# Residual addition and copy moved into the next round, mask constants set later, and the decay's products stacked along the partitions

### What does this kernel compute?

```python
def _gla(x, wq, wk, wv, wg1, bg1, wg2, bg2, wog, bog, wo):
    ...
    gate_hidden = _silu(xb @ wg1.T + bg1)                                   # 16 columns
    alpha = jax.nn.sigmoid((gate_hidden @ wg2.T + bg2) / GATE_TEMP)...      # the decay, 256 columns
    ...
    def step(S, qkva):
        q_t, k_t, v_t, a_t = qkva
        S = a_t[..., None] * S + k_t[..., :, None] * v_t[..., None, :]
        o_t = jnp.einsum('bhk,bhkv->bhv', q_t, S)
        return (S, o_t)
    ...
x = x + attn_out                                                            # the residual addition
normed = _rmsnorm(x, scale2)
ffn = _silu(normed @ w_gate.T) * (normed @ w_up.T) @ w_down.T
x = x + ffn
```

### What does the change do?

1. The name o.x (the residual addition) leaves the end of its round and stands in the next one, behind g.u0; z.y (the copy to y) moves from behind g.T to behind o.mean. The three order lists are changed throughout with it.
2. The initialisation on VectorE of the two sets of mask constants is split in two and set behind the first masking and the first transposes of part B.
3. The gate's hidden columns are made three times, at partitions 0, 32 and 64: w_g1 holds its 16 columns three times, gT is one tile with the high part in its rows 0 to 63 and the low part from row 64 on, and w_g2 holds high, low, high. The three products of the decay become one product over 128 partitions. The tiles gT and w_g2 are one instead of two each.

```diff
@@ orders
+W_STREAM.insert(W_STREAM.index("g.u1") + 1, "o.x")
-BEFORE = [(name, 0) for name in ["init", *chain(0)]]
+BEFORE = [(name, 0) for name in chain(0)]
+BEFORE.insert(1, ("init0", 0))
+BEFORE.insert(3, ("init1", 0))
...
-MERGED = ["g.T", "z.y", "rec7", "g.m0", "g.u0", "g.m1", "g.u1", "o.mean", "g.d0", "o.ln", "g.m2", "g.u2",
-        "g.d1", "g.m3", "g.u3", "o.T", "z.ln", "g.d2", "g.m4", "o.wo", "z.rms", "g.u4", "g.d3", "g.m5", "z.T", "g.u5",
-        "g.d4", "z.o0", "g.m6", "g.u6", "g.d5", "g.m7", "z.o1", "g.u7", "z.o2", "z.o3", "g.d6", "g.d7", "z.o4",
-        "g.end", "f1.ln", "z.o5", "z.o6", "z.o7", "f1.T", "og", "f1.rt", "f1.lg", "z.o8", "f1.m0c", "f1.mk", "rec0",
-        "f1.m0", "rec1", "f1.m1", "f1.d0", "rec2", "f1.m2", "f1.d1", "rec3", "f1.m3", "rec4", "f1.d2", "f1.m4",
-        "f1.d3", "rec5", "f1.m5", "rec6", "f1.d4", "f1.m6", "o.rms", "f1.d5", "f1.m7", "f1.d6", "f1.d7", "f1.end",
-        "o.x"]
...
+MERGED = ["g.T", "rec7", "g.m0", "g.u0", "o.x", "g.m1", "g.u1", "o.mean", "z.y", "g.d0", "g.m2", "o.ln",
+        "g.u2", "g.d1", "g.m3", "o.T", "g.u3", "z.ln", "g.d2", "g.m4", "o.wo", "z.rms", "g.u4", "g.d3", "g.m5", "z.T",
+        "g.u5", "g.d4", "g.m6", "g.u6", "z.o0", "g.d5", "g.m7", "g.u7", "z.o1", "z.o2", "z.o3", "g.d6", "g.d7",
+        "z.o4", "z.o5", "g.end", "z.o6", "z.o7", "f1.ln", "z.o8", "f1.T", "og", "f1.rt", "f1.lg", "f1.m0c", "f1.mk",
+        "rec0", "f1.m0", "rec1", "f1.m1", "f1.d0", "rec2", "f1.m2", "f1.d1", "rec3", "f1.m3", "f1.d2", "rec4",
+        "f1.m4", "rec5", "f1.d3", "f1.m5", "rec6", "f1.d4", "f1.m6", "o.rms", "f1.d5", "f1.m7", "f1.d6", "f1.d7",
+        "f1.end"]
...
 Z_NEXT = Z_START[1:] + steps("z.o", NOUT) + ["og"] + steps("rec", T8)[:CUT]
-Z_HERE = ["z.y"] + steps("rec", T8)[CUT:] + ["o.mean", "o.ln", "o.T", "o.wo", "o.rms", "o.x"]
+Z_HERE = ["z.y"] + steps("rec", T8)[CUT:] + ["o.mean", "o.ln", "o.T", "o.wo", "o.rms"]
 assert sorted(MERGED) == sorted(W_STREAM + Z_NEXT + Z_HERE) and sorted(FINAL) == sorted(W_STREAM + Z_HERE)
 
 
...
-    late.append((dram["wg1"].rearrange("(c p) n -> p c n", p=P), *(t[:, :, 0:NE] for t in w_g1), g1_raw[:, :, :]))
-    late.append((dram["wg2"], *(t[0:NE, :] for t in w_g2), g2_raw[:, :]))
+    thrice = [t[:, :, 0:3 * QUAD].rearrange("p c (r n) -> p c r n", n=QUAD)[:, :, :, 0:NE] for t in w_g1]
+    late.append((None, *thrice, g1_raw[:, :, :].unsqueeze(2).to_broadcast([P, NC, 3, NE])))
+    late.append((None, w_g2[:, :], w_g2[QUAD:2 * QUAD, :], g2_raw[:, :]))
+    last_loads = [(raw, src) for src, _, _, raw in late[NLATE:] if src is not None]
+    last_loads.append((g1_raw[:, :, :], dram["wg1"].rearrange("(c p) n -> p c n", p=P)))
+    for r in range(3):
+        last_loads.append((g2_raw[QUAD * r:QUAD * r + NE, :], dram["wg2"]))
+        last_loads.append((bg1[QUAD * r:QUAD * r + NE, :], dram["bg1"]))
     CENTRED = 2
...
             eng.wait_ge(late_hi, n + 1)
+            if n == len(late) - 1:
+                eng.wait_ge(late_lo, n)
+                raw, hi = g2_raw[QUAD:2 * QUAD, :], lo
             g.tensor_tensor(lo, raw, hi.bitcast(F32), ALU.subtract).then_inc(late_lo, 1)
+            if n == len(late) - 1:
+                eng.wait_ge(late_lo, n + 1)
...
-        def init(i):
-            for s in range(2):
-                link(v.memset(maskT[s][:, :], 0.0))
-                for n in range(3):
-                    v.memset(maskT[s][QUAD * (n + 1):QUAD * (n + 1) + 1, :], 1.0)
-                last = v.memset(lg[s][:, :, 0:TOPK], BIG)
-            link(last)
-            v.memset(const["tiny"][:, 0:1], 0.0).then_inc(x_out, 32)
+        def init(s):
+            link(v.memset(maskT[s][:, :], 0.0))
+            for n in range(3):
+                v.memset(maskT[s][QUAD * (n + 1):QUAD * (n + 1) + 1, :], 1.0)
+            link(v.memset(lg[s][:, :, 0:TOPK], BIG))
+            if s == 1:
+                v.memset(const["tiny"][:, 0:1], 0.0).then_inc(x_out, 32)
 
         def z_ready(i):
             eng.wait_ge(T[1]["src"], turn(FIRST - 1, 0) + 1)
-            for t in gT:
-                last = v.memset(t[:, :].bitcast(F32), 0.0)
-            link(last)
...
-            g_in = hf[0][0][0:NE, :]
-            link(v.tensor_copy(gT[0][0:NE, :], g_in))
-            v.tensor_tensor(gT[1][0:NE, :], g_in, gT[0][0:NE, :].bitcast(F32), ALU.subtract).then_inc(Z["ghs"], 1)
+            g_in, low_rows = hf[0][0], slice(2 * QUAD, P)
+            link(v.tensor_copy(gT[:, :], g_in))
+            v.tensor_tensor(gT[low_rows, :], g_in[low_rows, :], gT[low_rows, :].bitcast(F32),
+                            ALU.subtract).then_inc(Z["ghs"], 1)
...
-                ins = a.activation(hf[0][0][0:NE, :], src[0:NE, :], ACT.Silu, bias=bg1[:, :])
+                ins = a.activation(hf[0][0], src, ACT.Silu, bias=bg1[:, :])
...
-            for k, (a, b) in enumerate(PASSES):
-                last = t_.matmul(ps[:, bank, :], w_g2[a][:, c * P:(c + 1) * P], gT[b][:, :],
-                                 start=k == 0, stop=k == len(PASSES) - 1)
-            last.then_inc(Z["out"], 1)
+            t_.matmul(ps[:, bank, :], w_g2[:, c * P:(c + 1) * P], gT[:, :],
+                      start=True, stop=True).then_inc(Z["out"], 1)
```

More of the change, by code:

```diff
@@ L995 @@
         BEFORE += [(f"wt{k}", 0) for k in LATE_IN.get(_name, {}).get(_n, ())]
-OPEN = ["p1.mask", "f0.m0c", "z.ready", "f0.mk", "f0.m0", "p1.T", "f0.m1", "f0.d0", "f0.m2", "p1.wo", "p1.x",
[14 rows of a table removed]
+OPEN = ["f0.m0c", "p1.mask", "f0.mk", "z.ready", "f0.m0", "p1.T", "f0.m1", "f0.d0", "f0.m2", "p1.wo", "p1.x",
[14 rows of a table added]
 def opened(name):
@@ L1026 @@
 BEFORE += [opened(name) for name in OPEN]
-MERGED = ["g.T", "z.y", "rec7", "g.m0", "g.u0", "g.m1", "g.u1", "o.mean", "g.d0", "o.ln", "g.m2", "g.u2",
[5 rows of a table removed]
-        "o.x"]
-FINAL = ["g.T", "z.y", "rec7", "g.m0", "g.u0", "g.m1", "g.u1", "g.d0", "g.m2", "g.u2", "g.d1", "g.m3", "g.u3",
[4 rows of a table removed]
+MERGED = ["g.T", "rec7", "g.m0", "g.u0", "o.x", "g.m1", "g.u1", "o.mean", "z.y", "g.d0", "g.m2", "o.ln",
[6 rows of a table added]
+FINAL = ["g.T", "rec7", "g.m0", "g.u0", "g.m1", "o.x", "g.u1", "g.d0", "g.m2", "z.y", "g.u2", "g.d1", "g.m3",
[4 rows of a table added]
 Z_NEXT = Z_START[1:] + steps("z.o", NOUT) + ["og"] + steps("rec", T8)[:CUT]
-Z_HERE = ["z.y"] + steps("rec", T8)[CUT:] + ["o.mean", "o.ln", "o.T", "o.wo", "o.rms", "o.x"]
+Z_HERE = ["z.y"] + steps("rec", T8)[CUT:] + ["o.mean", "o.ln", "o.T", "o.wo", "o.rms"]
 assert sorted(MERGED) == sorted(W_STREAM + Z_NEXT + Z_HERE) and sorted(FINAL) == sorted(W_STREAM + Z_HERE)
@@ L1076, in block_part @@
     bg2, s1, s2 = sb("bg2", [P, NC], F32), sb("s1", [P, NC], F32), sb("s2", [P, NC], F32)
-    bg1, bog_all = sb("bg1", [NE, 1], F32), sb("bog_all", [P, D], F32)
+    bg1, bog_all = sb("bg1", [P, 1], F32), sb("bog_all", [P, D], F32)
     mu, var, rs = (sb(n, [P, NT * H], F32) for n in ("mu", "var", "rs"))
@@ L1091, in block_part @@
     prs = sb("pr", [P, NC, L], F32)
-    gT = two("gT", [P, L])
+    gT = sb("gT", [P, L], F32R)
     W["wo"] = split_home(nc, sb, "wo_b", [P, NC, D])
     w_gate, w_up, w_down, w_k, w_q, w_v, w_og, w_o = (pair for pair, _ in W.values())
-    w_g1, w_g2 = two("w_g1", [P, NC, P]), two("w_g2", [P, D])
-    g1_raw, g2_raw = sb("g1_raw", [P, NC, NE], F32), sb("g2_raw", [NE, D], F32)
+    w_g1, w_g2 = two("w_g1", [P, NC, P]), sb("w_g2", [P, D], F32R)
+    g1_raw, g2_raw = sb("g1_raw", [P, NC, NE], F32), sb("g2_raw", [P, D], F32)
     sq_rows = prs[:, :, :].rearrange("p a (b c) -> p (a b) c", c=D)
@@ L1171, in late_in @@
     def late_in(n):
-        return (late_raw, 16 * NLATE) if n < NLATE else (last_raw, 16 * (len(late) - NLATE))
-    small = [(t[:, :], dram[name]) for name, t in (("bg2", bg2), ("s1", s1), ("s2", s2), ("bg1", bg1))]
+        return (late_raw, 16 * NLATE) if n < NLATE else (last_raw, 16 * len(last_loads))
+    small = [(t[:, :], dram[name]) for name, t in (("bg2", bg2), ("s1", s1), ("s2", s2))]
     small += [(bog_all[:, :], dram["bog"].partition_broadcast(P))]
@@ L1215, in sp @@
                 eng.wait_ge(pads_cleared, 1)
-                for src, _, _, raw in late[NLATE:]:
-                    ld(raw, src, last_raw)
+                for out, in_ in last_loads:
+                    ld(out, in_, last_raw)
             if n == NGROUP - 2:
@@ L1301, in pads @@
                 g.memset(t[:, :, :].bitcast(F32), 0.0)
-            for t in w_g2:
-                last = g.memset(t[:, :].bitcast(F32), 0.0)
-            last.then_inc(pads_cleared, 1)
+            g.memset(bg1[:, :], 0.0)
+            g.memset(g2_raw[:, :], 0.0).then_inc(pads_cleared, 1)
         def bias(k, s):
@@ L1587, in gated @@
             v.tensor_copy(h[1][m % 2][0][:, :], buf).then_inc(G["hh"], 1)
-        parts = {"init": init, "z.ready": z_ready, "z.ln": z_ln, "z.rms": z_rms, "z.T": lambda i: low(z_turn(i, 0), 0, s1),
+        parts = {"z.ready": z_ready, "z.ln": z_ln, "z.rms": z_rms, "z.T": lambda i: low(z_turn(i, 0), 0, s1),
```

(1 more changed line is left out.)

### What did one profiled run look like?

How to read it: one execution, slowest core, us unless ns; L and a number is a source line. 1 busy time by engine, 2 the same in 40 slices (tenths; PEclk the granted TensorE clock), 3 DMA queues, 4 the chain that set the end, 5 groups by cost and what they waited for, 6 DMA issues and landing times.

```text
span 1743.7 us, 25260 instructions
## 1 busy us (share of the span) xinstructions
PE 1507.3 (86%) x8707; PEld 1069.4 (61%) x8756; DVE 1106.2 (63%) x2182; ACT 668.7 (38%) x927; POOL 551.5 (32%) x697
## 2 busy tenths in 40 slices
PE   4788898888988469999987898989989898998887
PEld 2333433333433158888866676868778786877666
DVE  3787786778776945555665866575755656574432
ACT  1266666566666312322234232323333342332211
POOL 5345543535632013423221421322322222232130
PEclk8699998999999869999989999999999999999997
DMA  5222222312212030110100101000010101001000
GB/s 144 49 54 63 61 56 51 68 41 64 57 42 47 8 117 25 37 49 25 44 13 25 25 1 37 1 20 17 0 36 0 36 0 36 0 0 25 1 13 12
DMA packets 56285, 60.99 MB, mean 35 GB/s; under 512 B 15637, under 2 KB 41509, under 8 KB 56221
## 3 DMA queue, kind: packets, MB, share of 16 engines
q1 hardware_dynamic: 42525, 43.85, 9.7%
q0 software_dynamic: 13408, 16.29, 4.4%
q10 hardware_dynamic: 288, 0.00, 0.0%
HBM read 25.48 MB, written 8.90 MB: 20 GB/s over the span
## 4 chain that ended last, share of the span: by engine, by line
PE 47%; issue 24%; DVE 13%; POOL 8%; ACT 5%; DMA 1%; POOLq 0%; DVEq 0%; SPq 0%; ACTq 0%
PE ps L1727 11%; PE ps L1755 8%; PE ps L810 6%; PE ps L783 4%; PE ps L797 3%; PE ps L744 3%; POOL h L1355 3%; PE ps L1738 3%; DVE mc L497 3%; POOL kT L1333 3%; PE ps L752 2%; PE ps L1713 2%; ACT pT0a L671 1%; PE ps L1767 1%; DVE race L601 1%
## 5 line engine op out<-in xcount | busy, mean ns | idle before, releaser
L497 DVE TENSOR_REDUCE mc<-ps 128x2 f32<-128x1024 f32 x256 | 306.3, 1220 | 48.1 <-PE ps L783 47.9
L1755 PE MATMUL ps<-w_hi,h 128*128 128x256 f32 x1024 | 223.3, 301 | 0.6 <-DVE h L1576 0.6
L250 POOL DMA_DIRECT2D k_st<-k_hi x256 | 123.8, 489 | 269.1 <-PE ps L797 253.8
L1636 ACT ACTIVATE h<-ps 128x512 fp32r<-128x512 f32 x128 | 76.5, 598 | 323.8 <-PE ps L1788 186.4
L1727 PE MATMUL ps<-xT_b,w_hi 128*128 128x512 f32 x512 | 173.0, 419 | 5.7 <-ACT maskT L1630 5.7
L1755 PEld LDWEIGHTS ps<-w_hi,h 128*128 128x128 f32 x1024 | 167.6, 190 | 6.1 <-DVE h L1576 4.2
L783 PE MATMUL ps<-k_st,q_st 48*128 48x512 f32 x512 | 139.1, 540 | 36.0 <-DVE mc L497 36.0
L1576 DVE SCALAR_TENSOR_TENSOR h<-ps,h 128x512 fp32r<-128x512 f32 x128 | 88.4, 691 | 117.8 <-ACT h L1636 116.3
L783 PEld LDWEIGHTS ps<-k_st,q_st 48*128 48x128 f32 x512 | 52.6, 202 | 169.3 <-DVE mc L497 83.0
L1355 POOL TENSOR_TENSOR h<-hf,h 128x512 fp32r<-128x512 f32 x64 | 82.8, 1293 | 222.6 <-DVE h L1587 222.6
L1755 PE MATMUL ps<-w_lo,h 128*128 128x256 f32 x512 | 143.6, 280 | 0.0
(11 more groups left out here) (260 smaller groups left out, 3433.5 us busy)
## 6 DMA issues: line engine op xcount, KB each, us to landing
q_st<-q_hi SPq DMA_DIRECT2D x256, 32.0 KB, 2.0
k_st<-k_hi POOLq DMA_DIRECT2D x256, 32.0 KB, 2.0
q_st<-q_lo SPq DMA_DIRECT2D x128, 32.0 KB, 2.1
k_st<-k_lo POOLq DMA_DIRECT2D x128, 32.0 KB, 2.0
x<-in_x_dram SPq DMA_DIRECT2D x8, 512.0 KB, 3.8
x_dram<-x SPq DMA_DIRECT2D x8, 512.0 KB, 2.9
yn<-x_dram SPq DMA_DIRECT2D x16, 256.0 KB, 4.4
x<-x_dram SPq DMA_DIRECT2D x16, 256.0 KB, 3.9
```

Of the source, the lines that this page charges most:

```text
L250: eng.dma_start((q_st, k_st)[which][par][64 * e + DH * r:64 * e + DH * r + DH, j, :].bitcast(F32), src[(2 * j + e) * DH:(2 * j + e + 1) * ...
L497: v.tensor_reduce(mc[par][:, qt, 2 * HU + j:MC:NPAIR], ps[:, at:at + 2, :], AX_X, ALU.max).then_inc(max_done, 1)
L1636: a.activation(h[s][m % 2][0][:, :], ps[:, RING[s] + m % 2, :], ACT.Relu).then_inc(F[s]["relu"], 1)
L1755: last = t_.matmul(ps[:, ACC[s] + t // 2, (t % 2) * D:(t % 2 + 1) * D], h[s][m % 2][a][:, t * P:(t + 1) * P], ws[k][:, m, :], start=m == 0 ...
```

### How fast was the old version?

| | us |
|---|---|
| median of 3 runs | 1740.57 (1738.17 to 1748.87) |
| the profiled execution | 1745.47 |
| its span | 1743.7 |
| TensorE (PE) busy | 1507.3 (86%) |
| VectorE (DVE) busy | 1106.2 (63%) |
| ScalarE (ACT) busy | 668.7 (38%) |
| GpSimd (POOL) busy | 551.5 (32%) |
| PE busy in 1100 to 1200 us (loop rounds) | 91.98 |
| DVE, ACT, POOL busy in the same stretch | 62.72, 33.37, 28.23 |
| mean granted clock there | 0.97 |
| granted clock from 1177.24 to 1182.00 us | 0.67 |

### What did the forecast say?

TensorE, about 92% busy in the last third's rounds, sets the time by its waits and own work. Gains of 28 + 6 + 10 + 2 = 46 us, less 6, give 40 us: 1700 us, range 1683 to 1719.

### Did it help?

The kernel now needs 2.8% less time.

The changed kernel took 1691.77 us (median of four runs, 1686.0 to 1695.6) against 1739.37 us before (four runs, 1734.83 to 1748.87): 47.6 us less, a ratio of 0.9717 with a 95% interval of 0.9665 to 0.9769. The profiled execution took 1686.0 us, the fastest of the four; its span is 1684.3 us (1743.7 before).

What follows compares the result with a forecast made beforehand.

Steps and rivals of the forecast that it cites:

- The wait at the head of the round: TensorE's wait at each round's head, 34.3 us in six rounds; moving addition and copy should remove 28 of 34 us.
- The clock behind the wait: TensorE products behind the gap ran at granted clock 0.67 against 0.97; about 1 us a round, 6 us in all, goes.
- The addition must leave the end of the round: Addition goes behind the first gate and up products, copy behind the second; together expected to remove 28 of 34 us.
- The stacked products: Decay on TensorE: 48 matmuls of 0.39 us become 16, saving 12.5 us, nearly all on the path, say 10.
- The mask constants: Initialisation moves behind the first masking: six memsets of 0.485 us and more, of which perhaps 2 us show.
- The 6 us taken off for new waits: Other engines used the gap to get ahead and the reordered recurrence may meet new waits: 6 us off the gain.
- The way to a slower time: Store not landed at the addition, later copy delays next block: seven rounds lose 4 us each, 1768 us; slower 0.03.

### Why was the prediction right in its cause, and off in the sizes of its terms?

**The main cause.** The gain comes from one instruction's place in one engine's order. The copy of the normalised input to y, 1.06 us on ScalarE, stood ahead of the first SiLU of each round and had to wait until GpSimd had added the residual, which had to wait until the store of the block before had landed; behind the copy came the SiLU's table load of 1.28 us. TensorE's second gate product waits for that SiLU, so it stood 5.5 us a round behind a DMA that it doesn't need. With the addition and the copy moved and nothing else changed the kernel took 1698.96 us against 1743.91 us before (ratio 0.9728, 0.9683 to 0.9773); with the copy alone moved it took 1694.12 us (ratio 0.9714, 0.967 to 0.9758); with both put back in the changed kernel it took 1732.13 us. The Trainium skill says in "TensorE: Matmul & The Clock Gate", "Architectural detail: the array is 16× 32×32, not 1× 128×128", that ScalarE's queue is strictly first in, first out. The trace agrees: in the kernel before ScalarE idled 6.48 us in front of the copy, and through the last 3.8 us of them the SiLU's product was already done.

**The wait at the head of the round, 28 of 34 us expected to go.** Right, and more went: all 34.3 us of the six waits at the head were gone with the move alone. In their place 4.0 us of waits for a later SiLU, behind the copy's new place, came up in five rounds; the re-sorted loop list of the changed kernel removed those.

**The clock behind the wait, 1 us a round, 6 us in all.** Right in kind, too small. In three loop rounds the same products took 279.08 us of TensorE's time before and 272.58 us with the move alone, 2.2 us a round, while the granted clock went from 0.97 to 1.00 of 2.4 GHz (from 1100 to 1200 us alone it was 0.98 before, not the 0.97 of the table). The same page of the Trainium skill, "What's actually happening", has two clocks, 1.2 GHz after idleness and 2.4 GHz when busy. By that rule the trace agrees: 0.67 behind the gap lies between one half and one. The wait and the clock together were forecast at 34 us; counted from the start of part B, the move alone shortened the kernel by 1135.8 - 1094.8 = 41.0 us.

**The addition must leave the end of the round.** The forecast took both moves as the cure. With the copy alone moved, GpSimd went on idling 94.2 us in six waits for the store, and the kernel was as fast. Leaving the addition late cost TensorE 1.9 us of short waits in five rounds. The addition's place is not part of the cause.

**The stacked products, 10 us.** This step failed in size. The 12.5 us on TensorE were right (32 products of 0.39 us), but "nearly all of it on the path" was not: with the stacked products issued three times over the kernel took 1687.93 us, no more than the changed kernel's 1691.77 us by these runs. In the traces it took 5.2 us more from the start of part B to the sixth store of an output block, behind which none of these products stands, and 3.2 us more to the end. Part of the rest turned into waits. These products alternate between two PSUM banks with ScalarE's copies of 0.60 us, and with 0.39 us of product instead of 1.2 us before the bank is needed again, TensorE waits for the copy: 2.7 us in six waits in front of the single products, none in front of the threefold ones. In three rounds these are 1.4 us of the 3.4 us that TensorE idled more with single products; the other 2.0 us stood in front of other instructions.

**The mask constants, 2 us.** Failed in size the other way: with them set first again the changed kernel took 1702.64 us, 10.9 us more. They stood in full on VectorE's way to the first masking: the first copy of a mask came 5.5 us later. The clock of the 20 us behind it was 0.88 instead of 1.00, and from there to the first store of an output block the kernel lost 4.6 us more: the products took 7.7 us longer than in a kernel with the constants set late (mean granted clock 0.96 and 0.98), and TensorE idled 3.1 us less. The trace of the kernel before had shown the six memsets at 0.485 us each, and it held the answer: in the kernel before TensorE waited 7.34 us for the masked tokens that VectorE made only behind them, in the changed one 2.21 us. The Trainium skill says in "VectorE: DVE Perf Modes", "Zero memsets can be issued as uint32 (trn2)", that a memset takes one cycle an element whatever the type. The trace agrees: 512 bf16 elements on a single partition took 0.485 us, 512 fp32 elements on each of 128 partitions took 0.485 us too, and 512 of bf16 on 128 partitions, issued as 256 of uint32, 0.272 us.

**The 6 us taken off for new waits.** The re-sorted lists did not cost but gain: with the old lists the changed kernel took 1695.99 us, and 2.5 us more from the start of part B: 5.1 us more in the opening, 0.6 us less in the five rounds and 2.0 us less behind them. The last 2.0 us cannot be put down to the lists, as the same difference stood in the kernel with threefold products, which has the new ones. The re-sorted list is not better by itself: under it with the move undone a round took 102.6 us, against 101.0 before.

**The way to a slower time** (the store not landed when GpSimd gets to the addition, 4 us a round) did not happen: no idle time for the store stands in front of the addition in the changed kernel.

So the sum of 40 us against the measured 47.6 came out near although most of its terms were off. Counted from the start of part B, the wait and its clock, set at 34 us, were worth 41.0 us with the move alone and 48.1 us when the move was taken out of the changed kernel; the constants, set at 2, were worth 10.2; the lists, set at -6, 2.5; the stacking, set at 10, 3 to 5. That the stacking's error and the constants' nearly cancelled was luck. The whole is 54.5 us between the two profiled executions, of which that of the changed kernel is the fastest of its four, and 47.6 us by the medians.

### What carries over to other kernels?

When TensorE waits for an engine, look at what that engine's own order holds in front of the needed instruction; a copy of 1.06 us that waited for a transfer cost some 7 us a round here, and moving that one instruction was nearly the whole cure. The engine with the longest idle time (GpSimd, 95 us for a store) can be harmless: follow the wait from TensorE backwards. Saving products that feed two banks drained by another engine pays less once TensorE waits for the drain, and serial set-up on VectorE ahead of the first product counted in full.

### What did the runs show that was not expected?

- The same code ahead of part B ended at 599 to 614 us in the profiled executions of the eight kernels. An effect of some us is seen in marks counted from the start of part B and not in the medians, whose ranges are 6 to 17 us wide.
- Moving 4.9 us of set-up behind the first masking changed the granted clock of the 20 us behind the first copy of a mask: it was 0.88 to 0.90 in all four kernels that set the constants first (the kernel before, the move alone, the copy alone, the changed kernel with the constants first), and 1.00 in the four that set them later.
- GpSimd's addition of 128x1024 took 2.34 us (median) in the kernel before, where it stands in the gap at the head of the round, and 2.39 us in the changed one, where TensorE and VectorE work beside it. That their work is the reason is not shown.
- ScalarE's table load of 1.28 us was part of the gap in the kernel before, as it stood behind the late copy; in the changed kernel it runs while ScalarE waits for its product.
